# Input tiles common to all four stages, opened a stage ahead, with other closing orders at the stages' ends

### Which function is being tuned?

```python
x = _layernorm(x + _L0_gnn_ref(x, adj, ...))  # 2 rounds: scores from two projections, exp * adj, attention, norm, relu
x = _layernorm(x + _L1_gnn_ref(x, adj, ...))  # 2 rounds: softmax of h h^T, masked; left, right and self projections, norm, relu
x = _layernorm(x + _L2_gnn_ref(x, adj, ...))  # 12 heads of attention with adj as an added bias
x = _layernorm(x + _L3_gnn_ref(x, adj, ...))  # as L1, 1 round
```

### What was edited?

The tiles h_f, h_hi and h_lo, which each stage had of its own, become tiles of all stages, allocated (behind a spacer of 64 floats) ahead of the constants' rows. In its last visit each stage now transposes the next stage's first pair and writes its h_f, h_hi and h_lo; the next stage only raises the semaphores in place of that work. In mha's last visit VectorE finds maxima and scales the sums earlier; at the end of the two-round digcn stage the residual moves behind the bias and the sums; the last stage has another order of closing, without the ScalarE pass of the norm, and stores its last two graphs one by one. The loops over the pairs between the first and the last are not changed.

```diff
...
+    def place_inputs(self, nc, ctx):
+        tile = lambda name, shape, dt: ctx.enter_context(nc.sbuf_tensor(name, [P] + shape, dt))
+        self.apart = tile("apart", [64], F32)
+        self.h_hi = [tile(f"h_hi{p}", [KC, GB, S], F32R) for p in range(2)]
+        self.h_lo = [tile(f"h_lo{p}", [KC, GB, S], F32R) for p in range(2)]
+        self.h_f = tile("h_f", [KC, GB, S], F32)
     def enter(self):
...
+            def hand_over(v):
+                act.wait_ge(tp_ready, v + 1)
+                for b in range(GB):
+                    act.activation(h_f[:, :, b], tp[:, b, 0:H].rearrange("p (c s) -> p c s", c=KC), ACT.Copy)
+                for b in range(GB):
+                    i = act.activation(h_hi[0][:, :, b], tp[:, b, 0:H].rearrange("p (c s) -> p c s", c=KC), ACT.Copy)
+                i.then_inc(hh_ready, 1)
             def take_hi(j, v):
...
                     open_visit(ni, nl, np_, v + 1)
+                else:
+                    hand_over(v + 1)
                 exps(v)
...
                 mask_scores(it, k, v)
-                if has_next:
-                    open_lo(nl, np_, v + 1)
+                open_lo(nl, np_, v + 1)
                 mask_exps(k, v)
...
                         i = pe.transpose(tp[:, b, H:512], adjin[p][:, b], ident[:])
+                i.then_inc(tp_ready, 1)
+            def hand_over(v):
+                pe.wait_ge(h_ready, v)
+                pe.wait_ge(x_loaded[0], base + 16 * NIT + 16)
+                for b in range(GB):
+                    for c in range(KC):
+                        i = pe.transpose(tp[:, b, c * P:(c + 1) * P], xin[0][:, b, c * P:(c + 1) * P], ident[:])
                 i.then_inc(tp_ready, 1)
...
             if next_adj is None:
+                store(NIT - 1, 0)
+                for b in range(GB):
+                    sp.wait_ge(end_o_ready, b + 1)
+                    sp.dma_start(x_out[(2 * NIT - 1) * GB + b], o[1][:, b]).then_inc(stored[1], 16)
                 for p in range(2):
-                    store(NIT - 1, p)
-                for p in range(2):
-                    sp.wait_ge(stored[p], base + 16 * NIT + 16)
+                    sp.wait_ge(stored[p], base + 16 * NIT + 16 * (p + 1))
...
                     scale_rows(pi, pp, v - 1)
+                ending = next_adj is None and final(it) and k == n - 1
+                if ending:
+                    shift_rows(pi, pp)
                 if k < 2 and not first(it):
                     out_norm(it - 1, k)
-                if has_prev and pl == L - 1:
+                if has_prev and pl == L - 1 and not ending:
                     shift_rows(pi, pp)
...
                     open_hi(nl, np_, v + 1)
+                elif next_adj is not None:
+                    act.wait_ge(tp_ready, v + 2)
+                    open_hi(0, 0, v + 1)
                 take_self(0, k % 2, v)
...
                 if next_adj is None:
-                    norm(NIT - 1, L - 1, 1, n * NIT - 1)
                     out_variance(NIT - 1, 0)
                     output(NIT - 1, 0)
-                    out_variance(NIT - 1, 1)
-                    output(NIT - 1, 1)
-            open_visit(0, 0)
-            open_hi(0, 0, 0)
+            act.sem_inc(f_ready, 1)
+            act.sem_inc(hh_ready, 1)
             act.wait_ge(consts.loaded, consts.total)
...
         def _(dve):
+            dve.sem_inc(h_ready, 1)
             dve.memset(v_hi[:, :, :, H:HS].bitcast(F32), 0.0).then_inc(dconst, 1)
...
                     shared.low_weight(dve, w_first + NW + k - n + 2)
-                if has_next:
+                if has_next or next_adj is not None:
                     open_visit(nl, np_, v + 1)
-                if done:
+                if done and not (next_adj is None and final(it) and k == n - 1):
                     out_shift(it - 1, k)
...
                     tail.output(dve, 1)
-                if has_prev and pl == L - 1:
+                if has_prev and pl == L - 1 and (has_next or next_adj is None):
                     residual(pi, pp)
...
                 row_sums(n * NIT - 1)
-                add_bias(L - 1, n * NIT - 1)
-                add_own(n * NIT - 1)
-                close_sums(1, n * NIT - 1)
                 if next_adj is None:
-                    finish()
-            def finish():
-                close_stats(n * NIT - 1)
-                close_variance(n * NIT - 1)
-                shift(n * NIT - 1)
+                    finish(n * NIT - 1, 2 * NIT - 1)
+                else:
+                    add_bias(L - 1, n * NIT - 1)
+                    close_sums(1, n * NIT - 1)
+                    residual(NIT - 1, 0)
+                    add_own(n * NIT - 1)
+            def finish(v, g):
+                close_sums(1, v)
+                dve.wait_ge(rs_ready, v + 1)
+                dve.wait_ge(tn_ready, v)
+                for b in range(GB):
+                    dve.scalar_tensor_tensor(cx[:, b, 0:H], consts.row[:, 3 * L - 3], rs[:, b, 0:1], cx[:, b, 0:H],
+                                             ALU.mult, ALU.add).then_inc(u_ready, 1)
+                    dve.wait_ge(u_ready, GB * v + b + 1)
+                    dve.scalar_tensor_tensor(cx[:, b, 0:H], consts.row[:, 3 * L - 2], rs[:, b, 1:2], cx[:, b, 0:H],
+                                             ALU.mult, ALU.add).then_inc(z_ready, 1)
+                    if b == 0:
+                        out_shift(NIT - 2, 1)
+                    dve.wait_ge(z_ready, GB * v + b + 1)
+                    dve.wait_ge(own_ready, GB * v + b + 1)
+                    dve.tensor_tensor(cn[:, b], cx[:, b, 0:H], own[:, b], ALU.add).then_inc(cn_ready, 1)
+                    dve.wait_ge(cn_ready, GB * v + b + 1)
+                    dve.bn_stats(stats[:, b], cn[:, b]).then_inc(st_ready, 1)
+                close_variance(v)
+                dve.wait_ge(t3_ready, g)
+                for b in range(GB):
+                    dve.scalar_tensor_tensor(t2[:, b], cn[:, b], mv[:, b, 0:1], g_row, ALU.subtract,
+                                             ALU.mult).then_inc(end_t2_ready, 1)
                 out_stats(NIT - 1, 0)
                 out_variance(NIT - 1, 0)
+                dve.wait_ge(rr_ready, v + 1)
+                dve.wait_ge(y_ready, g)
+                dve.wait_ge(xin_free[1], NIT)
+                dve.wait_ge(o_ready, g - 1)
+                for b in range(GB):
+                    dve.wait_ge(end_t2_ready, b + 1)
+                    dve.scalar_tensor_tensor(t3[:, b], t2[:, b], rr[:, b:b + 1], b_row, ALU.mult, ALU.add).then_inc(end_t3_ready, 1)
+                for b in range(GB):
+                    dve.wait_ge(end_t3_ready, b + 1)
+                    dve.scalar_tensor_tensor(y[1][:, b], t3[:, b], 0.0, xres[1][:, b], ALU.max, ALU.add).then_inc(end_y_ready, 1)
                 out_shift(NIT - 1, 0)
-                g = 2 * NIT - 1
-                dve.wait_ge(tn_ready, n * NIT)
-                dve.wait_ge(t3_ready, g)
-                dve.tensor_tensor(t2[:], tn[:], g_row.unsqueeze(1).broadcast_to([P, GB, H]), ALU.mult).then_inc(t2_ready, 1)
-                dve.wait_ge(t2_ready, g + 1)
-                dve.tensor_tensor(t3[:], t2[:], b_row.unsqueeze(1).broadcast_to([P, GB, H]), ALU.add).then_inc(t3_ready, 1)
-                residual(NIT - 1, 1)
-                out_stats(NIT - 1, 1)
+                for b in range(GB):
+                    dve.wait_ge(end_y_ready, b + 1)
+                    dve.bn_stats(ystats[:, b], y[1][:, b]).then_inc(yst_ready, 1)
                 out_variance(NIT - 1, 1)
-                out_shift(NIT - 1, 1)
+                dve.wait_ge(ymv_ready, GB * (g + 1))
+                dve.tensor_scalar(yv[:].unsqueeze(2), ymv[:, :, 1:2], 1e-5, None, ALU.add).then_inc(yv_ready, 1)
+                dve.wait_ge(yr_ready, g + 1)
+                dve.wait_ge(stored[1], base + 16 * NIT)
+                for b in range(GB):
+                    dve.tensor_scalar(o[1][:, b], y[1][:, b], ymv[:, b, 0:1], yr[1][:, b:b + 1], ALU.subtract,
+                                      ALU.mult).then_inc(end_o_ready, 1)
...
             tail.out_variance(dve, tail_pairs[0])
-            open_visit(0, 0, 0)
             dve.wait_ge(consts.loaded, consts.total)
...
                 project(3, it, l, p, v)
-                if has_next:
+                if has_next or next_adj is not None:
                     open_visit(ni, nl, np_, v + 1)
...
                 project(5, it, l, p, v)
-            open_visit(0, 0, 0, 0)
+            pe.sem_inc(tp_ready, 1)
             halves(pe, L, half, lambda: None)
...
         def _(act):
-            def open_visit(b, p, v):
+            def open_visit(b, p, v, hand_over):
                 act.wait_ge(tp_ready, GB * v + b + 1)
                 after(act, v_done, GB * (v - 1))
+                if hand_over:
+                    act.activation(h_f[:, :, b, :], x_bank()[:, 0:H].rearrange("p (c s) -> p c s", c=KC), ACT.Copy)
```

(61 more changed lines are left out.)

### Where does the old version spend its time?

How to read it: one execution, slowest core, us unless ns; L and a number is a source line. 1 busy time by engine, 2 the same in 40 slices (tenths; PEclk the granted TensorE clock), 3 DMA queues, 4 the chain that set the end, 5 groups by cost and what they waited for, 6 DMA issues and landing times. The chain is left out here.

```text
span 2919.2 us, 67508 instructions
## 1 busy us (share of the span) xinstructions
PE 2844.0 (97%) x21632; PEld 2751.5 (94%) x21632; DVE 2401.5 (82%) x5897; ACT 1921.1 (66%) x4968; POOL 1473.3 (50%) x1446
## 2 busy tenths in 40 slices
PE   8999999999998999999999997999999998999997
PEld 7999999999998999999999997989899897999997
DVE  5887888888887888888888887888888886999998
ACT  4444454454455677676676675888888886777775
POOL 1323323323324554554554554565665654777776
PEclk9999999999999999999999998999999999999998
DMA  6111011011011011011011011211111111122211
GB/s 180 33 43 43 29 43 43 29 49 37 29 57 58 28 38 36 27 38 36 27 38 36 27 37 31 71 38 50 39 49 50 38 50 45 60 63 75 63 63 58
DMA packets 124413, 137.39 MB, mean 47 GB/s; under 512 B 8128, under 2 KB 124352, under 8 KB 124352
## 3 DMA queue, kind: packets, MB, share of 16 engines
q1 hardware_dynamic: 124352, 136.62, 15.0%
HBM read 82.06 MB, written 54.53 MB: 47 GB/s over the span
## 5 line engine op out<-in xcount | busy, mean ns | idle before, releaser
L296 PE MATMUL g_pj<-w_hi,g_h_hi 128*128 128x384 f32 x2112 | 730.1, 346 | 6.0 <-DVE g_h_lo L1267 2.9
L296 PE MATMUL g_pj<-w_hi,g_h_lo 128*128 128x384 f32 x2112 | 712.0, 337 | 0.0
L296 PE MATMUL g_pj<-w_lo,g_h_hi 128*128 128x384 f32 x2112 | 482.6, 337 | 0.0
L296 PEld LDWEIGHTS g_pj<-w_hi,g_h_hi 128*128 128x128 f32 x2112 | 398.7, 189 | 10.9 <-DVE g_v_lo L1290 3.7
L296 PEld LDWEIGHTS g_pj<-w_hi,g_h_lo 128*128 128x128 f32 x2112 | 399.2, 189 | 0.0
L296 PEld LDWEIGHTS g_pj<-w_lo,g_h_hi 128*128 128x128 f32 x2112 | 377.8, 188 | 0.0
L1752 ACT ACTIVATE mh_e_s<-mh_a_s,mh_nb 128x128 f32<-128x128 f32 x768 | 297.0, 394 | 1.5 <-DVE mh_nb L1846 1.3
L1061 POOL TENSOR_TENSOR g_own<-g_vself,g_bself 128x384 f32<-128x384 f32 x192 | 191.9, 1011 | 205.4 <-ACT g_bself L1139 149.6
L1675 POOL TENSOR_TENSOR mh_e_s<-mh_e_s,mh_rd 128x512 f32<-128x512 f32 x192 | 195.5, 1046 | 119.6 <-DVE mh_rd L1863 119.6
L1133 ACT ACTIVATE g_v_hi<-g_pj 128x384 fp32r<-128x384 f32 x384 | 180.5, 483 | 90.1 <-PE g_pj L296 90.1
L476 POOL TENSOR_TENSOR g_sd<-g_vs,half_c 128x2 f32<-128x2 f32 x63 | 43.8, 695 | 349.5 <-DVE g_vs L668 349.5
(11 more groups left out here) (213 smaller groups left out, 8631.0 us busy)
## 6 DMA issues: line engine op xcount, KB each, us to landing
x<-o SPq DMA_DIRECT2D x96, 384.0 KB, 2.8
xin<-x SPq DMA_DIRECT2D x96, 384.0 KB, 3.4
xin<-in_x SPq DMA_DIRECT2D x32, 384.0 KB, 3.4
out_x<-o SPq DMA_DIRECT2D x32, 384.0 KB, 2.8
adjin<-in_adj SPq DMA_DIRECT2D x64, 128.0 KB, 3.0
adjin<-adj_t SPq DMA_DIRECT2D x64, 128.0 KB, 3.1
adj_t<-g_adj_t SPq DMA_DIRECT2D x32, 128.0 KB, 2.2
raw<-in_L_gnn_W_left SPq DMA_DIRECT2D x3, 576.0 KB, 6.4
```

What stands on the lines that cost most here:

```text
L296: last = pe.matmul(out, a, b, start=(first and i == 0), stop=(close and i == len(products) - 1))
```

### How fast was the old version?

| | before |
|---|---|
| time, median of 3 (lowest, highest) | 2919.23 us (2918.13, 2921.03) |
| profiled execution, its own time | 2920.86 us |
| its span | 2919.2 us |
| TensorE busy | 2844.0 us (97%) |
| VectorE busy | 2401.5 us (82%) |
| ScalarE busy | 1921.1 us (66%) |
| GpSimd busy | 1473.3 us (50%) |
| mean granted clock | 0.99 |

### What happened to the run time?

Change in run time: -0.26%.

| | before | after |
|---|---|---|
| time, median (lowest, highest) | 2919.82 us (2918.13, 2921.03) | 2912.15 us (2910.73, 2914.00) |
| span of the profiled execution | 2919.2 us | 2911.1 us |
| TensorE busy | 2844.0 us | 2842.8 us |

The ratio is 0.9974, with a 95% interval of 0.9966 to 0.9983: 7.7 us faster, inside the range and in the direction that was forecast.

What follows compares the result with a forecast made beforehand. TensorE was taken to bound the loops without a gap, so only the borders and the end could move: 1.5, 3.5, 2 and 2.5 us sum to 9.5, and 2919.2 - 9.5 = 2909.7 us, range 2903 to 2916.

Steps and rivals of the forecast that it cites:

- First border: Gat's end: transposes and copies ahead of the barrier save about 2.5 us, last visit exposes about 1; 1.5 us net.
- Second border: Into mha: only what VectorE sheds counts, 2.7 us plus a 1.87 us wait ahead of the barrier; 3.5 of 4.5 counted.
- the forecast 2.7: Second border: VectorE sheds two remainders of 0.56 us and the 1.58 us wait for mh_h_hi.
- The wrong term: Second border, ahead of the barrier: the residual no longer imposes the 1.87 us wait for GpSimd's sums on the closing sums.
- Third border: Mha's end: shorter wait before the last transposes, and the next stage's transposes gone behind the barrier; 2 us counted.
- the forecast 1: Third border: the 5.79 us wait before the last transposes shrinks by about 1 us, as exponentials come later behind the hand-over.
- End: Program end: norm's ScalarE pass goes, row sums no longer wait, last output goes out in two halves; 2.5 us.
- the late own term that was feared: End: the last graph's own term may arrive late; stalling closings are part of the 2921 us opposite case; slower 0.06.
- nothing in the loops changes: Loops: TensorE is the bound without gaps and nothing changes, so only the three borders and the end can move.

### Why was the prediction right, and where it was wrong?

The time went from 2919.8 to 2912.2 us, 7.7 us less. The main cause is the hand-over: each stage's last visit now transposes, rounds and splits the next stage's first input ahead of the barrier of all engines. With the hand-over alone taken out of the changed kernel the time was 2918.8 us, no longer apart from the kernel before (ratio 0.9996, 0.9986 to 1.0006), so the hand-over, on top of the other two parts, carries 6.6 us; between the traces of those two kernels it is 3.0 us at the first border (about 1.3 of them a lower granted clock there in the run without it, 0.88 against 0.91), 2.8 at the second, nothing at the end, and 0.6 us the other way at the third; another 1.8 us lie in the start and in the two-round digcn loop, where the orders of the two are the same. The other two parts, the new place of the tiles and the closing orders (the changed orders at the stages' ends), nearly cancel, and their own sizes are less sure: with only the new place of the tiles the kernel took 2925.6 us (ratio 1.002), with the place and the closing orders 2918.8, so +5.8 and -6.8 us by the medians; by the traces of single executions it is +1.4 and -2.7 us. The closing order at the end of the program shows in every trace: in the five kernels that have it the end takes 44.2 to 44.4 us, and 46.7 in the two without. The hand-over without the closing orders was not run.

- **First border: predicted 1.5 us, measured 1.67 between the same matmuls of the two traces.** The mechanism held. Before, TensorE waited at the barrier, transposed for 1.51 us and waited 0.96 us for the copy; after, its scores start right behind the barrier. The last visit pays 0.5 us for it: from the scores of the last gat visit to TensorE's first matmul behind the barrier it is 10.51 us, before 10.01. In all four kernels with the hand-over (the changed one and those with its tiles 32, 64 and 96 bytes lower) this border takes 88.6 to 88.7 us, and 90.3 in the kernel before and with the place alone.
- **Second border: predicted 3.5 us, measured 2.26; one term was sized too large.** It was right that VectorE, which works off the former stage's tail, sets the pace there: from the barrier to the remainder that TensorE waits for it took 16.74 us, before 19.32, 2.6 us less of the forecast 2.7, and TensorE's own head start was lost in a longer wait for VectorE, 6.22 instead of 4.47 us. The wrong term is the closing order ahead of the barrier, forecast to give most of a wait of 1.87 us for GpSimd. That wait went, but the barrier came no earlier: counted from the start of the last visit's scores, VectorE starts behind it after 23.3 us, and after 22.0 in the kernel before. Ahead of the barrier the hand-over adds its remainders, 1.01 us; a small sum took 0.88 us where it had taken 0.16; and TensorE's last product of the stage, for which the closing sums wait, ended 16.5 us after those scores instead of 14.3, at a granted clock of 0.90 instead of 1.00. In the three kernels with the same orders and the tiles 32, 64 and 96 bytes lower, that visit kept the full clock, its last product ended after 15.0 us and VectorE starts behind the barrier after 21.8 us: 0.2 us is all that the two changes gave ahead of it. Without the hand-over the closing order showed no gain here (93.45 us, and 92.93 in the kernel before), but that visit too ran at a lower clock, 0.89, so the order's own worth stays open. About 1.2 us of the gain came back behind it: the matmuls after TensorE's wait for VectorE ran at the full clock from 3.5 us on, and from 6.4 us on in the kernel before.
- **Third border: predicted 2 us, measured 1.48.** The wait before the last transposes of mha shrank by 1.4 us, near the forecast 1. What the opened stage saves behind the barrier (0.85 us of transposes, 0.96 us of waiting) was lost ahead of it: from those transposes to the next stage's scores it is 16.89 us, and was 17.00. In that stretch three matmuls of 384 columns took 1.31 us, and 0.77 in the kernel before, at the same place of the program: TensorE ran at the lower of its two clocks there, 1.2 GHz. What is saved at this border goes with that clock: in the four kernels with the same orders it is 1.5 us at a granted clock of 0.88 from 2430 to 2485 us (the changed kernel), and 3.0, 3.6 and 4.7 us at 0.91, 0.94 and 0.97 (the tiles 32, 64 and 96 bytes lower). Without the hand-over it is 2.1 us at 0.94, so by the kernel at the same clock the hand-over gives some 1.5 us here, an estimate from two single executions. The three matmuls in the timeline of TensorE and the next stage's transposes and scores, kernel before:

```profile
2454.51 0.77 PE L296 MATMUL mh_ra<-w_hi 128*128 128x384 f32 x3
...
2461.27 0.85 PE L1467 MATMUL g_tp<-ident,xin 128*128 128x128 f32 x6 [1.68 <-PEq L31]
2463.07 2.52 PE L1475 MATMUL g_us<-g_h_f 128*128 128x128 f32 x12 [0.96 <-ACT g_h_f L1114]
```

The same three and the scores in the changed kernel:

```profile
2449.34 1.31 PE L304 MATMUL mh_ra<-w_hi 128*128 128x384 f32 x3
...
2457.43 1.64 PE L1538 MATMUL g_us<-h_f 128*128 128x128 f32 x12 [1.83 <-ACTq L1277]
```

Busy time by stretch at that place, changed kernel (after the stretch and its length come the busy times of TensorE, its weight loads, VectorE, ScalarE and GpSimd, then the granted clock, here half):

```profile
2449.40:2452.00 2.60, 2.60 (x10) 2.60 (x9) 0.00 (x0) 0.60 (x1) 0.00 (x0) 0.50 0.02 6
```

A stretch as long in the kernel before:

```profile
2454.60:2457.20 2.60, 2.52 (x35) 2.00 (x33) 0.72 (x2) 0.61 (x2) 0.11 (x1) 1.00 0.02 6
```

- **End: predicted 2.5 us, measured 2.33.** The norm's ScalarE pass is gone, and the late own term that was feared costs a wait of 0.73 us on VectorE, no more.
- **The step that failed: "nothing in the loops changes".** No order in them changed, but the tiles that their matmuls read lie elsewhere, and that moved both loops by as much as all the borders: gat by -4.91 us, mha by +5.56. The prediction came out near the time since the two nearly cancel, and that was luck. That the place did it is shown by the kernel before with nothing but the new place: its mha matmuls step at 116.7 ns (113.3 in the kernel before) and its gat matmuls at 116.7 (117.8), exactly as in the changed kernel. And the changed kernel with these tiles 32 bytes lower stepped at 119.6 and 119.8 ns and took 2919.4 us; 96 bytes lower, on a multiple of 128 bytes, its mha loop was back at 113.3 ns and the time at 2905.3 us (ratios to the kernel before on the same chip 0.9999 and 0.9946).

Of VectorE's tail at the second border one part was there before and stayed: its two writes of o take 3.94 us together, while GpSimd runs two operations of its own (2.85 and 1.84 us), and a like pair takes 0.87 us later, when GpSimd has nothing to do. Timeline of VectorE in the changed kernel:

```profile
1787.61 3.94 DVE L203 TENSOR_SCALAR o<-y,mh_last_ymv,mh_last_yr 128x384 f32<-128x384 f32 x2
...
1796.15 0.87 DVE L203 TENSOR_SCALAR o<-y,mh_last_ymv,mh_last_yr 128x384 f32<-128x384 f32 x2 [0.81 <-POOL mh_last_yr L197]
```

GpSimd in the same stretch:

```profile
1786.55 2.85 POOL L175 TENSOR_TENSOR work<-work,c_row 128x768 f32<-128x768 f32 x1
1789.49 1.84 POOL L177 TENSOR_TENSOR work<-work,c_row 128x768 f32<-128x768 f32 x1
```

The Trainium skill (SBUF — State Buffer, section "SBUF: two separate sides") says that VectorE in some modes and GpSimd share a pair of ports which one holds for a whole instruction while the other waits; the trace agrees, with 3.94 against 0.87 us and the pair of VectorE's writes ending only after GpSimd's second operation, and no run here took the collision away.

### What carries over to other kernels?

Opening the next stage ahead of a barrier is worth what the engine that arrives last sheds, not what the fastest one gains: look behind the barrier for the first long wait, and count the work of the engine that it names. A change of order that also moves tiles is two changes: compare the steps of the same matmuls in the loops before crediting the orders, and try a spacer of a few bytes. A wait that a new order removes ahead of a barrier is easily filled again: at the second border 1.87 us of waiting went, and the remainders and a slower small sum took 1.7 us in their place. And before an order is credited or blamed, compare the granted clock of the same stretch in both traces: at the third border four kernels with the same orders differ by 3.2 us.

### What did the runs show of the hardware?

A matmul with 256 float32 columns of h as the moving operand (the one that is streamed, while a 128x128 block of weights was loaded before) steps at a pace that depends on the byte at which h lies in its partition. In the mha loop: 113.3 ns with h on a multiple of 128 bytes (two places, bytes 169344 and 139648), 118.3 with 32 bytes over one (139680), 119.8 with 64 (139712), 116.7 with 96 (139744). In the gat loop, with h at bytes 139648, 139680, 139712 and 139744: 115.8, 118.2, 119.6 and 116.7 ns, and 117.8 ns at byte 178016, also 96 over. So the remainder by 128 isn't the whole of it, nor is the mechanism known; the weights lay at the same bytes throughout. Nor is it settled what keeps gat from 113.3 ns. In the digcn loops h is the loaded operand of the products with the weights: there its tiles went from a multiple of 128 bytes to 96 over as well, and the loops moved by 0.06 and 0.10 us. The Trainium skill (SBUF — State Buffer, section "Operand start alignment") says that an operand must start at a multiple of its element size, as a matter of legality. All the places tried here do, and the runs show that they differ in speed: 113.3 to 119.8 ns in the mha loop.
